# The denominator's guard moved behind the reciprocal, into the output product, in a Macaron block with linear attention

## The diff under test

Before, three VectorE operations stand in a pair: a maximum of the denominators with 1e-6 into `den`, its reciprocal, and one product over both heads. Now the reciprocal reads the denominators directly from `avs`. The guard becomes a minimum of the reciprocal with 1e6, inside the product as its first operation. The product is a three-operand instruction, one for each of the two heads (128x256 each), and the second of them signals. The tile `den` and the semaphore of the maximum are gone.

```diff
                 dve.wait_ge(av_filled, n)
-                dve.tensor_scalar(den[:], av_rows[:, :, :, HEAD], EPS_DEN, None, ALU.max).then_inc(den_max_set, 1)
-                dve.wait_ge(den_max_set, n)
-                dve.reciprocal(rden[:], den[:]).then_inc(rden_set, 1)
+                dve.reciprocal(rden[:], av_rows[:, :, :, HEAD]).then_inc(rden_set, 1)
                 dve.wait_ge(rden_set, n)
-                dve.tensor_tensor(o_rows[:].rearrange("p c (e j) -> p e c j", e=2), av_rows[:, :, :, 0:HEAD],
-                                  rden[:].unsqueeze(3).to_broadcast([P, 2, NC, HEAD]), ALU.mult) \
-                    .then_inc(out_rows_set, 1)
-
+                for e in range(2):
+                    last = dve.scalar_tensor_tensor(
+                        o_rows[:, :, e * HEAD:(e + 1) * HEAD], rden[:, e, :].unsqueeze(2).to_broadcast([P, NC, HEAD]),
+                        1.0 / EPS_DEN, av_rows[:, e, :, 0:HEAD], ALU.min, ALU.mult)
+                last.then_inc(out_rows_set, 1)
```

More of the change, by code:

```diff
@@ L157, in macaron_kernel @@
         tail_rows = {"ln2": kT[:, 1, :], "ffn2": kT[:, 0, :]}
-        den, rden = sb("den", [P, 2, NC]), sb("rden", [P, 2, NC])
+        rden = sb("rden", [P, 2, NC])
         o_rows = sb("o_rows", [P, NC, P])
@@ L237, in macaron_kernel @@
         half_filled = sem("half_filled")
-        den_max_set, rden_set = sem("den_max_set"), sem("rden_set")
+        rden_set = sem("rden_set")
         out_rows_set = sem("out_rows_set")
```

## The computation

```python
Q = _phi((x @ Wq).reshape(b, t, H, DH)).transpose(0, 2, 1, 3)     # _phi(x) = elu(x) + 1
K = _phi((x @ Wk).reshape(b, t, H, DH)).transpose(0, 2, 1, 3)
V = (x @ Wv).reshape(b, t, H, DV).transpose(0, 2, 1, 3)
KV = jnp.einsum('bhti,bhtj->bhtij', K, V)
S = jnp.cumsum(KV, axis=2)
z = jnp.cumsum(K, axis=2)
num = jnp.einsum('bhti,bhtij->bhtj', Q, S)
den = jnp.maximum(jnp.einsum('bhti,bhti->bht', Q, z), EPS_DEN)[..., None]   # EPS_DEN = 1e-6
out = (num / den).transpose(0, 2, 1, 3).reshape(b, t, H * DV)
return out @ Wo
```

## Where the time went without the edit

| what | before |
|---|---|
| median of 3 runs | 537.96 us (537.84 to 539.24) |
| the profiled execution's own time; its span | 539.49 us; 537.7 us |
| TensorE matmul busy | 502.8 us (94%) |
| VectorE busy | 408.0 us (76%) |
| ScalarE busy | 327.9 us (61%) |
| GpSimd busy | 158.4 us (29%) |
| chain that ended last, by engine | PE 65%, DVE 24%, ACT 5%, issue 5%, POOL 1% |

### Its profile

One profiled execution on the slowest core, in us unless ns is written; L12 is line 12 of the kernel. 1 busy time (PEld: TensorE's weight loads), 2 busy tenths in 40 slices (PEclk: granted clock), 3 DMA queues, 4 the chain that ended last, 5 costly groups with the idle time before them and its releaser, 6 DMA issues.

```text
span 537.7 us, 19243 instructions
## 1 busy us (share of the span) xinstructions
PE 502.8 (94%) x8294; PEld 419.4 (78%) x8294; DVE 408.0 (76%) x1105; ACT 327.9 (61%) x655; POOL 158.4 (29%) x177
## 2 busy tenths in 40 slices
PE   5899789989999899999999999998999989999986
PEld 4677667877888778887888778887888868787776
DVE  5689777786688876887778876879778885678654
ACT  4568556667556576566756675566756657556442
POOL 5105230342233440423305322233303242033322
PEclk9899999999999999999999999999999999999999
DMA  7000000000000000000000000000000000000101
GB/s 224 17 15 10 2 2 23 2 2 3 2 22 2 9 15 16 9 2 23 1 21 3 3 22 1 22 2 4 22 1 2 3 18 6 3 3 1 23 1 39
DMA packets 11906, 8.10 MB, mean 15 GB/s; under 512 B 1456, under 2 KB 11312, under 8 KB 11824
## 3 DMA queue, kind: packets, MB, share of 16 engines
q1 hardware_dynamic: 10992, 6.49, 4.5%
q10 hardware_dynamic: 832, 0.39, 0.3%
HBM read 4.79 MB, written 2.10 MB: 13 GB/s over the span
## 4 chain that ended last, share of the span: by engine, by line
PE 65%; DVE 24%; ACT 5%; issue 5%; POOL 1%; DMA 0%; DVEq 0%
DVE probs L1176 7%; PE sc L659 6%; PE pr_k L514 5%; PE pr_q L514 5%; PE avs L677 5%; PE mx L497 4%; PE ks L616 4%; PE sc L514 4%; PE pr_k L623 3%; PE avs L696 3%; PE avs L514 3%; PE mx L466 2%; PE mx L468 2%; PE mx L467 2%; PE ks L640 2%
## 5 line engine op out<-in xcount | busy, mean ns | idle before, releaser
L371 POOL TENSOR_TENSOR oT_lo<-oT,oT_hi 128x512 fp32r<-128x512 f32 x63 | 84.8, 1346 | 163.3 <-ACT oT L1003 163.3
L1176 DVE TENSOR_TENSOR probs<-sc,causal 128x512 f32<-128x512 f32 x128 | 82.3, 685 | 23.5 <-PE sc L659 23.1
L1160 DVE SCALAR_TENSOR_TENSOR kT<-e_k,r_k 128x512 f32<-128x512 f32 x64 | 44.2, 690 | 27.4 <-ACT r_k L971 27.4
L1160 DVE SCALAR_TENSOR_TENSOR qT<-e_q,r_q 128x512 f32<-128x512 f32 x64 | 44.5, 695 | 23.9 <-ACT r_q L978 23.0
L977 ACT ACTIVATE e_q<-pr_q 128x512 f32<-128x512 f32 x64 | 38.4, 599 | 34.6 <-PE pr_q L514 34.6
L659 PE MATMUL sc<-qT,kT 64*64 64x128 f32 (+1 forms) x2048 | 54.9, 245 | 0.0
L989 ACT ACTIVATE k_rows<-pr_k 128x384 f32<-128x384 f32 x64 | 31.5, 492 | 38.4 <-PE pr_k L623 38.4
L659 PEld LDWEIGHTS sc<-qT,kT 64*64 64x64 f32 x2048 | 49.0, 134 | 1.7 <-issue 1.7
L970 ACT ACTIVATE e_k<-pr_k 128x512 f32<-128x512 f32 x64 | 38.7, 604 | 14.7 <-PE pr_k L514 14.6
L1189 DVE TENSOR_TENSOR o_rows<-avs,rden 128x512 f32<-128x512 f32 x64 | 44.3, 692 | 2.2
L623 PE MATMUL pr_k<-turns_and_swap,kT 128*128 128x128 f32 x192 | 33.9, 285 | 12.3 <-DVE kT L1160 12.3
(11 more groups left out here) (240 smaller groups left out, 1225.9 us busy)
## 6 DMA issues: line engine op xcount, KB each, us to landing
x_in<-in_L_attn_x SPq DMA_DIRECT2D x15, 64.0 KB, 2.4
x_in<-in_L_attn_x SPq DMA_DIRECT2D x7, 128.0 KB, 2.1
out<-x SPq DMA_DIRECT2D x7, 128.0 KB, 2.3
out<-x SPq DMA_DIRECT2D x14, 64.0 KB, 2.4
w_raw<-in_L_attn_Wv SPq DMA_DIRECT2D x1, 512.0 KB, 4.3
w_raw<-in_L_attn_Wk SPq DMA_DIRECT2D x1, 512.0 KB, 5.1
w_raw<-in_L_attn_Wq SPq DMA_DIRECT2D x1, 512.0 KB, 5.9
wo_raw<-in_L_attn_Wo SPq DMA_DIRECT2D x1, 512.0 KB, 6.7
```

What stands on the lines that cost most here:

```text
L371: pool.tensor_tensor(oT_lo[:, p, :], oT[:, p % 2, :], oT_hi[:, p, :].bitcast(F32), ALU.subtract) \
L1160: dve.scalar_tensor_tensor(to[:, p % 3, :], e[:], 1.0, r[:], ALU.min, ALU.add).then_inc(phi_set, 1)
L1176: dve.tensor_tensor(probs[:, p % 2, e, :, :].rearrange("p (n m) t -> p n m t", n=2), sc[e][:].rearrange("p (n m t) -> p n m t", n=2, t=P), ...
```

## Expected

VectorE was taken to set the pace in 32 of 64 pairs, TensorE's projections elsewhere. A pair saves 0.19 - 0.07 - 0.03 = 0.09 us, 32 pairs 2.9 us, giving 535.1 us, range 533.2 to 537.6 us.

## Measured

New time over old: 0.9978, so close to no change.

The changed kernel takes 537.26 us (median of 20 runs, 535.70 to 538.63) against 537.97 us before (20 runs, 537.69 to 539.47). The ratio is 0.9978, with a 95% interval of 0.9968 to 0.9988. The kernel is faster by 0.7 us, where 2.9 were forecast. The time lies within the range, but the change is a quarter of the likeliest case and falls into "within 0.3%", which had a chance of 0.22.

What follows compares the result with a forecast made beforehand.

Steps and rivals of the forecast that it cites:

- the likeliest case: Whole kernel: 535.1 us, a saving of 2.9 us; faster by over 0.3% had a chance of 0.68.
- within 0.3%: Whole kernel: the outcome of a time within 0.3% of the kernel before, chance 0.22.
- What bounds the kernel: VectorE often sets the pace in late pairs and batch turns, 32 of 64; elsewhere TensorE's projections lie on the chain.
- The price of the division: Per pair in VectorE's division: maximum off 0.19 us, second product 0.07, reciprocal reading PSUM 0.03; saves about 0.09 us.
- The number of pairs: 32 of the 64 pairs have the division on the chain: late pairs of each batch and the turn to the next.
- The strongest way to a slower kernel: Each half-size product holds VectorE 0.46 us, not 0.34; a pair loses 0.15 us, about 542.8 us; slower by over 0.3%: 0.10.
- VectorE's busy time: VectorE's summed busy time hardly falls, because two overlapping products count 0.84 us against 0.69.

## Review

### Why the prediction was wrong

The main cause: with its order kept, the change is worth 3.4 us, and it lost most of that in one place. In the second batch the faster division let GpSimd's subtraction start 0.07 us ahead of VectorE's keys' phi, where before it had started 0.05 us behind. The keys' phi then took 1.74 us instead of 0.68, TensorE stood idle 1.68 us instead of 0.64, and in the trace its clock went to half behind that. With only the order of these two put back, by one wait of GpSimd in the second batch, the changed kernel took 534.76 us against 538.17 us for the kernel before; the same wait in the kernel before changed nothing (538.16 us), and holding the keys there in the kernel before made it slower (540.09 us).

- **What bounds the kernel: right.** The prediction put VectorE on the chain in the late pairs of a batch and TensorE elsewhere. After the change, from the third batch on, the starts of the division gain at pairs 4 to 7, 0.12 to 0.14 us each and once 0.18, and nothing in pairs 1 to 3.
- **The price of the division: right in kind, small in size.** The prediction took 0.19 us for the maximum off, 0.07 for the second product and 0.03 for reading PSUM, and got 0.09 us a pair. Measured from the first operation to the sum behind it, the division went from 1.04 to 0.90 us, 0.14 less. The second product costs 0.06 us (0.67 us from its start to the state's sum, 0.61 before), and reading PSUM costs nothing: 200 ns against 203; the 0.03 us were an allowance that no row showed.
- **The number of pairs: too high.** 32 pairs stood on the chain before, which at 0.14 us would be 4.5 us. Some 0.1 us is given back at the turn from batch to batch, and the first batch gains only 0.33 us and the second 0.20. In the trace of the kernel with the order put back, from the first division to VectorE's last instruction, the gain over the kernel before is 3.1 us, what 22 divisions save. The other 0.3 of the 3.4 us lies behind that instruction, where the two traces take 3.5 and 3.2 us to their end; no run shows why. That the sum of 2.9 us lies so near to 3.1 is luck: a saving that was too small and a count that was too high.
- **The step that failed: that 32 pairs on the chain save 2.9 us at the end.** The sum passes the saving on to the end as if the rest of the order stayed where it was, and it has no term for what an earlier VectorE and an earlier GpSimd run into. The keys' phi (of pair 7) and GpSimd's subtraction (of pair 3) met in seven batches with a margin of 0.05 us, and the trace of before showed it: the subtraction took 1.78 us there instead of its usual 1.28. In the second batch the queries' phi and GpSimd came forward by 0.62 us, the mask and the keys' phi only by 0.50 us, and the order turned; what was left of the 3.4 us was 0.7. In the other six batches the margin of 0.05 us held.
- **What it cost.** In runs at an undisturbed clock the changed kernel took about 535.9 us, 2.0 us less than the 537.9 of the kernel before. With the order put back it was 3.4 us less, so the hold costs about 3.4 - 2.0 = 1.4 us. That the undisturbed runs have the hold is argued from these times, since the one trace of the changed kernel is of a disturbed run; there the next division comes 1.05 us later at that pair, and where a fall of the clock follows, the one behind it another 1.17 us. The 11 runs of the middle group, in which the median lies, took another 537.3 - 535.9 = 1.4 us. Together: 3.4 - 1.4 - 1.4 = 0.6 us, against the 0.7 measured. Which fall each of these runs had is not on record: 5 of the 20 runs of the kernel before are 1.3 us longer too, and its profile has a fall at the head alone.
- **The strongest way to a slower kernel did not come.** The prediction's rival needed products of half the size that hold VectorE for 0.46 us each; two hold it for 0.67 us together.
- **VectorE's busy time: wrong, and without weight.** The prediction said that it would hardly fall; it fell by 5.6 us. The 10.1 us of the maximum are gone, and the products count 48.1 us against 44.3. That is 0.75 us for two overlapping ones, where the prediction counted 0.84.

What in the runs disturbs the clock is not wholly settled. A clock of 0.83 from 10 to 20 us stands in the profile of before too, so part of the runs with a lower clock may owe it to the head of the kernel; only one run of the changed kernel has its clock shown by windows. That the fall at 115 us goes with the idle stretch is borne out by the two traces that have both, and by the five runs with the order put back, which lie within 0.1 us of each other and have no fall. But with the keys held in the kernel before, three of six runs took 539.5 to 539.6 us at a clock of 0.999 or 1.000, so the stretch is not followed by a fall every time. Five runs are few to tell how often the fall at the head comes with the kernel whose order was put back.

### What to carry to other kernels

Before a saving on one engine is summed up over its occurrences, look in the trace of before for instructions of VectorE and GpSimd that start within 0.1 us of each other, and for one of the two that is longer than its group's mean: there the order can turn, and the loser should be the engine with slack. It need not turn at every such place: here it did in one batch of seven. An explicit wait on the engine with slack fixes that order, and costs nothing when the engine would be held anyway (538.16 against 538.17 us). Where a kernel's times fall into groups, read the mean granted clock of each run before comparing medians.

### What the runs showed of the hardware

In these traces VectorE and GpSimd hold each other off for some operations, and the one that starts second is the one that takes longer. The keys' phi reads two tiles of SBUF: started 0.07 us behind GpSimd's subtraction, it took 1.74 us and ended 0.54 us behind the subtraction's end; started 0.05 us ahead, it took 0.68 us, and the subtraction took 1.78 instead of 1.28 us. The queries' phi, which also reads two tiles of SBUF, started 0.59 us behind such a subtraction in the first batch of the kernel before, took 1.24 us instead of 0.69 and ended 0.54 us behind it too. The masks, which read one tile of PSUM and one of SBUF, took 0.67 to 0.69 us at all 62 places of that trace where one runs beside the subtraction for over 0.3 us. The Trainium skill, "SBUF — State Buffer", section "Who interferes with whom", says that a VectorE instruction with two SBUF inputs contends with a GpSimd instruction that reads SBUF, and that "issue order, not op shape, decides who blocks". The traces agree, in both orders, with 1.05 us on one side and 0.50 us on the other.

TensorE's clock went from 1.00 to 0.50, 2.4 to 1.2 GHz, behind idle stretches of 1.68 and 1.99 us, and stayed at 1.00 behind 0.61 and 0.64 us at the same place. The length alone does not decide it: an idle stretch of 1.49 or 1.50 us stands at about 12 us in every trace, and the clock fell within 1 us of its end in the kernel before, with or without the wait, and in the changed one, but not with the order put back or with the keys held. In the changed kernel it was low from about 116.4 to 119.8 us, and the division behind it came 1.30 us later than the gain of a pair would have it. So a hold of 1.05 us on TensorE's path cost more than twice its length in that run.
